# Chunk 0's broadcast rows: half of the partitions by DMA, the other half by copies on two engines

## The chip, the cores and the metric

The kernel runs on one core of a Trainium2 chip. The metric is the time of one execution on the device in microseconds (us); the median of three runs is given. One further execution was recorded by the hardware profiler, and all rows of the trace come from it.

## What is computed

A batch of 512 rows looks up 39 embedding tables (16 numbers each), runs three layers of a compressed interaction network over them, and then a small three-layer perceptron. Cut to what matters:

```python
e = stack([tbl_f[ids[:, f]] for f in range(39)], axis=1)          # 512 x 39 x 16
h = e
for W, b in ((W0, b0), (W1, b1), (W2, b2)):
    z = einsum('bfd,bgd->bfgd', e, h)                              # every field times every row of h
    cur = relu(einsum('bfgd,fgl->bld', z, W) + b[None, :, None])   # 128 channels
    h, direct = cur[:, :64], cur[:, 64:]                           # the last layer: direct = cur
    outs.append(direct)
y = mlp(concat([concat(outs, axis=1).sum(-1), dense_ctx], axis=1))
```

## The kernel before

The batch is cut into 16 chunks of 32 rows, so a chunk has 32 x 16 = 512 columns. GpSimd (POOL) gathers the table rows of a chunk (ten indirect DMAs of up to 128 rows, line 312) into `looked_up`. SyncE (SP) stores them to a scratch tensor in HBM (`store_x`, five DMAs; the first three need only the first five gathers, the last two need all ten) and loads them back in two layouts. `pair_x` (lines 376 to 391) is what layer 0 multiplies: 117 partitions, seven tiles of 512 columns and one more tile that ScalarE (ACT) copies into PSUM as `x_psum`; for chunk 0 it comes in four DMAs, later in three. `field_x` (`load_field_x`, line 393) is what layers 1 and 2 multiply: 20 tiles on 128 partitions, in which every partition of a block holds the same row of fields (a load whose source is read again for each partition). Partitions 0 to 31 and 96 to 127 hold one set of fields, partitions 32 to 95 another. It is loaded in five parts of four tiles, and each part in three blocks: 64 partitions (512 KB), 32 partitions (256 KB), 32 partitions (256 KB). There are two buffers, for even and odd chunks.

All these DMAs go out on SP's one queue, in the order in which SP issues them.

A step of the main loop does layer 1 and layer 2 of chunk c, with layer 0 of chunk c+1 between them. The work of a layer is cut into units of two tiles. VectorE (DVE) makes the product of a unit (`field_x` or `pair_x` times the layer's input in PSUM, line 612). A unit of kind N goes to TensorE (PE) as it is. A unit of kind S or D is split in two: ACT makes a rounded high part (`z_hi`, line 510), then POOL (kind S, line 323) or DVE (kind D, line 621) the rest (`z_lo`), and PE makes three passes with them (line 697). In the order of the program a step's units are layer 1 N S D S N S D S N N, numbered U0 to U9 here, then layer 0 of the next chunk S D S N, U10 to U13, then layer 2, which starts with half a tile, then N and N. Every engine takes the units in this order. After layer 1's last matmul ACT turns its sums into the input of layer 2 (`finish_layer1`); this stands in ACT's order behind the high part of U12.

Before the loop, chunk 0's layer 0 is done alone: four products on DVE (line 681), 14 matmuls on PE (line 731), then `finish_layer0` on ACT, two ACTIVATEs into `hidden1` and one into `direct01`. At the start ACT and DVE also prepare the weights; these lie in the `field_x` buffer of the odd chunks, the other buffer is free from the beginning.

Of the kernel before, what the change touches and what calls it, by code (L numbers as in the profile page):

```python
# [11 lines left out]
CHUNK_B = 32  # L12
# [108 lines left out]
FIRST_PARTS = 2  # L121
PART = 2
FIELD_PARTS = len(LAYER[1]) // PART
assert FIELD_PARTS * PART * UNIT == TILES

# [29 lines left out]
def build(nc, ids, bases, table, w0a, w0b, w1, w2, cin_b, dense, wt1, wt2, wt3, bt1, bt2, out):  # L155
    ctx = ExitStack()
    with ctx:
# [93 lines left out]
        field_x_loaded = [[sem(f"field_x{u}_part{g}_loaded") for g in range(FIELD_PARTS)] for u in range(2)]  # L251
        w_staged = [sem(f"w{layer}_staged") for layer in range(3)]
# [32 lines left out]
        STORE_INC = 5 * 16  # L285
        PAIR_X_INC = 16
# [67 lines left out]
        def _(sp):  # L354
            def store_x(c):

                u, turn = c % 2, c // 2

                def store(first_row, j0, j1, lanes):
                    n = lanes * CHUNK_B  # L360
                    dst = bass.AP(x_dram.tensor, (c * ROWS_X + first_row) * COLS,
                                  [[DIM, n], [LANES * COLS, j1 - j0], [1, DIM]])
                    sp.dma_start(dst, looked_up[0:n, u, j0:j1, :]).then_inc(x_stored[u], 16)  # L363

                sp.wait_ge(gathered_early[u], (turn + 1) * 16 * WRAP_GATHERS)
                store(1, 0, WRAP_GATHERS, LANES)
                store(1 + FIELDS, 0, WRAP_GATHERS, LANES)
                j, lane = divmod(HALF, LANES)
                assert j < WRAP_GATHERS
                dst = bass.AP(x_dram.tensor, c * ROWS_X * COLS, [[DIM, CHUNK_B], [1, DIM]])  # L370
                sp.dma_start(dst, looked_up[lane * CHUNK_B:(lane + 1) * CHUNK_B, u, j, :]).then_inc(x_stored[u], 16)
                sp.wait_ge(gathered_late[u], (turn + 1) * 16 * (GATHERS - WRAP_GATHERS))
                store(1 + WRAP, WRAP_GATHERS, GATHERS - 1, LANES)
                store(1 + (GATHERS - 1) * LANES, GATHERS - 1, GATHERS, LAST_LANES)
# [88 lines left out]
        def _(act):  # L463
# [111 lines left out]
        def _(dve):  # L575
# [62 lines left out]

            def products(s, units):
# [4 lines left out]
                for i, unit in enumerate(units):  # L644
# [19 lines left out]
                    if unit.layer == 1 and within == 0:  # L664
                        dve.wait_ge(field_x_loaded[s.u][part], (s.turn + 1) * FIELD_X_INC)
# [7 lines left out]
            for unit in LAYER[0]:  # L673
# [7 lines left out]
                nc.vector.tensor_tensor(first_z[:, tiles], pair_x[:, tiles], h, ALU.mult).then_inc(first_z_ready, 1)  # L681

# [167 lines left out]
```

## Time and profile before

| | |
|---|---|
| median of 3 runs | 637.13 us (636.8 to 637.63) |
| the profiled execution | 641.3 us, its span from first to last instruction 639.5 us |
| TensorE busy | 598.6 us, 94% of the span |
| VectorE busy | 546.4 us, 85% |
| GpSimd busy | 493.7 us, 77% |
| ScalarE busy | 329.2 us, 51% |

The busy share is an average over stages; the first 76 us differ from all that follows, and the change lies in them.

### The profile page before, as it was taken

Reading aid. Unit: us, or ns where it says so; the run is one execution under the profiler, and the core shown is the slowest. Engines: PE = TensorE matmul, PEld = TensorE weight load, DVE = VectorE, ACT = ScalarE, POOL = GpSimd, SP = SyncE. Lnnn points to the kernel's source line nnn. Section 1 sums busy time; section 2 is a strip of 40 time slices with the busy share of each in tenths; the row PEclk is TensorE's granted clock in tenths of the full one; section 3 lists DMA queues with packets and bytes.
Section 4 is the critical chain, followed back from the end, with each engine's and each line's share of the span. In section 5 each row is a group of like instructions: output and inputs, shape, how many; then the busy total and the mean of one; then the engine's idle time right before and its main releaser. Section 6 shows DMA issues by size and latency. Waiting matters only on the chain.

```text
span 639.5 us, 6292 instructions
## 1 busy us (share of the span) xinstructions
PE 598.6 (94%) x1990; PEld 368.2 (58%) x1990; DVE 546.4 (85%) x526; ACT 329.2 (51%) x382; POOL 493.7 (77%) x307
## 2 busy tenths in 40 slices
PE   0177899999999999999999999999999999999998
PEld 0034556665666666665756666666656666666453
DVE  2246899999999999999999999999999999999530
ACT  4133555556556545555555566455555555554213
POOL 6765789998989898888989898888889884656230
PEclk9988899999999999999999999999999999999899
DMA  6589997989899899789797979788997969902000
GB/s 233 131 232 254 246 253 181 231 196 256 205 245 211 244 233 290 178 234 204 203 230 191 232 193 239 171 226 171 267 195 199 240 167 225 207 8 71 0 1 0
DMA packets 59881, 122.97 MB, mean 192 GB/s; under 512 B 40024, under 2 KB 43096, under 8 KB 47597
## 3 DMA queue, kind: packets, MB, share of 16 engines
q1 hardware_dynamic: 53748, 117.67, 73.0%
q0 software_dynamic: 5120, 1.29, 1.9%
q10 hardware_dynamic: 980, 3.63, 1.6%
q8 instruction: 15, 0.25, 0.2%
q14 instruction: 18, 0.15, 0.1%
HBM read 120.58 MB, written 1.97 MB: 192 GB/s over the span
## 4 chain that ended last, share of the span: by engine, by line
PE 86%; DMA 5%; SPq 3%; POOL 2%; issue 1%; ACT 1%; DVE 1%; ACTq 0%
PE acc L697 81%; DMA pair_x<-x_scratch 4%; PE acc L725 3%; POOL looked_up L312 1%; SPq L399 1%; PE zp L779 1%; SPq L363 1%; ACT z_hi L510 1%; DVE z L612 1%; PE spare L739 1%; DVE whole L612 0%; PE x_psum L739 0%; PE acc L739 0%; PE hidden L739 0%; DMA bases_sb<-in_bases 0%
## 5 line engine op out<-in xcount | busy, mean ns | idle before, releaser
L323 POOL TENSOR_TENSOR z_lo<-z,z_hi 128x1024 fp32r<-128x1024 f32 x142 | 339.9, 2395 | 84.5 <-ACT z_hi L510 82.1
L697 PE MATMUL acc<-whole,w_whole 128*128 128x512 f32 (+1 forms) x542 | 254.3, 604 | 0.0
L510 ACT ACTIVATE z_hi<-z 128x1024 fp32r<-128x1024 f32 x142 | 150.4, 1059 | 189.3 <-DVE z L612 152.0
L312 POOL DMA_INDIRECT looked_up<-in_table,rows_all x160 | 153.1, 957 | 33.0 <-issue 25.4
L697 PE MATMUL acc<-z_hi,w_hi 128*128 128x512 f32 (+1 forms) x442 | 170.5, 467 | 2.4 <-ACT z_hi L510 2.4
L612 DVE TENSOR_TENSOR whole<-field_x,hidden 128x1024 f32<-128x1024 f32 x144 | 163.7, 1155 | 10.3 <-ACT hidden L488 5.6
L697 PEld LDWEIGHTS acc<-whole,w_whole 128*128 128x128 f32 (+1 forms) x542 | 102.6, 192 | 106.5 <-issue 100.2
L697 PE MATMUL acc<-z_lo,w_hi 128*128 128x512 f32 (+1 forms) x442 | 139.7, 397 | 4.3 <-DVE z_lo L621 4.1
L697 PE MATMUL acc<-z_hi,w_lo 128*128 128x512 f32 (+1 forms) x442 | 138.2, 394 | 0.0
L612 DVE TENSOR_TENSOR z<-field_x,hidden 128x1024 f32<-128x1024 f32 x112 | 135.9, 1214 | 0.0
L697 PEld LDWEIGHTS acc<-z_hi,w_hi 128*128 128x128 f32 (+1 forms) x442 | 84.0, 190 | 53.0 <-issue 34.4
L697 PEld LDWEIGHTS acc<-z_lo,w_hi 128*128 128x128 f32 (+1 forms) x442 | 81.7, 189 | 29.2 <-POOL z_lo L323 6.5
L621 DVE TENSOR_TENSOR z_lo<-zp,z_hi 128x1024 fp32r<-128x1024 f32 (+1 forms) x79 | 96.2, 1217 | 0.0
L697 PEld LDWEIGHTS acc<-z_hi,w_lo 128*128 128x128 f32 (+1 forms) x442 | 83.5, 189 | 18.7
L510 ACT ACTIVATE z_hi<-zp 128x1024 fp32r<-128x1024 f32 (+1 forms) x79 | 81.1, 1026 | 17.9 <-DVE zp L612 7.7
L612 DVE TENSOR_TENSOR zp<-field_x,hidden 128x1024 f32<-128x1024 f32 x64 | 78.3, 1224 | 2.3 <-DMA field_x<-x_scratch 1.8
L488 ACT ACTIVATE hidden<-acc,cin_b_sb 64x512 f32<-64x512 f32 x64 | 41.6, 650 | 55.9 <-PE acc L697 41.5
L488 ACT ACTIVATE direct<-acc,cin_b_sb 64x512 f32<-64x512 f32 (+1 forms) x48 | 32.9, 686 | 19.7 <-PE acc L725 18.9
L612 DVE TENSOR_TENSOR z<-pair_x,x_psum 117x1024 f32<-117x1024 f32 x30 | 36.4, 1213 | 0.0
L731 PE MATMUL acc<-field_x 117*128 117x512 f32 x14 | 8.9, 808 | 29.2 <-DVE field_x L681 29.2
L595 DVE TENSOR_TENSOR half<-field_x,hidden 64x512 f32<-64x512 f32 x16 | 10.9, 679 | 27.2 <-ACT hidden L488 27.2
L627 DVE TENSOR_REDUCE sums<-direct 128x32 f32<-128x512 f32 x32 | 20.4, 676 | 10.0 <-ACT direct L488 10.0
(46 smaller groups left out, 143.4 us busy)
## 6 DMA issues: line engine op xcount, KB each, us to landing
field_x<-x_scratch SPq DMA_DIRECT2D x80, 512.0 KB, 10.0
field_x<-x_scratch SPq DMA_DIRECT2D x160, 256.0 KB, 11.9
pair_x<-x_scratch SPq DMA_DIRECT2D x15, 1170.0 KB
pair_x<-x_scratch SPq DMA_DIRECT2D x17, 468.0 KB
pair_x<-x_scratch SPq DMA_DIRECT2D x16, 234.0 KB
field_x<-in_w ACTq DMA_DIRECT2D x2, 1280.0 KB, 9.3
looked_up<-in_table,rows_all POOLq DMA_INDIRECT x160, 8.2
x_scratch<-looked_up SPq DMA_DIRECT2D x32, 40.0 KB, 11.7
```

The source lines that it names most:

```text
L312: pool.indirect_dma_start(looked_up[0:n, u, j], None, table, bass.IndirectOffsetOnAxis(ap=rows_all[0:n, at:at + 1], axis=0),).then_inc((ga ...
L323: nc.gpsimd.tensor_tensor(z_lo[at, LO.slot(s.c, unit), 0:unit.n], z[at, Z.slot(s.c, unit), 0:unit.n], z_hi[at, HI.slot(s.c, unit), 0:unit. ...
L363: sp.dma_start(dst, looked_up[0:n, u, j0:j1, :]).then_inc(x_stored[u], 16)
L488: return nc.scalar.activation(dst, src, ACT.Relu, bias=bias)
L510: nc.scalar.activation(z_hi[at, slot, 0:unit.n], src, ACT.Copy).then_inc(hi_ready, 1)
L595: nc.vector.tensor_tensor(half[:], field_x[0:HIDDEN, s.u, 0], hidden2[0:HIDDEN], ALU.mult).then_inc(half_ready, 1)
L612: nc.vector.tensor_tensor(dst, x, h, ALU.mult).then_inc(ready, 1)
L621: nc.vector.tensor_tensor(z_lo[at, LO.slot(s.c, unit), 0:unit.n], zp[at, ZP.slot(s.c, unit), 0:unit.n], z_hi[at, HI.slot(s.c, unit), 0:uni ...
L627: nc.vector.tensor_reduce(out=sums[:, k, cols], in_=src.rearrange("p (b d) -> p b d", d=DIM), axis=AX.X, op=ALU.add).then_inc(summed, 1)
L697: done = nc.tensor.matmul(dst, w[at, k], v[at, k], start=start and k == 0, stop=stop and k == unit.n - 1)
L725: nc.tensor.matmul(acc_of(2, s)[:], w_half[:], half[:], start=False, stop=True).then_inc(half_used, 1)
L731: done = nc.tensor.matmul(first_acc[:], staged[0][:, t], first_z[:, t], start=t == 0, stop=t == TILES0 - 1)
```

## The change

For chunk 0 alone, DMAs bring `field_x` to partitions 0 to 31 (named LOW) and 32 to 63 (HIGH), one block of 32 partitions and 256 KB for each of the five parts. ACT or DVE copy each block to the partitions that hold the same fields: LOW from 0 to 31 to 96 to 127, HIGH from 32 to 63 to 64 to 95. ACT makes eight of the ten copies (32 partitions x 2048 numbers), DVE two. Three of the blocks (LOW of parts 0, 1 and 2) are issued before the `pair_x` loads of layer 0; HIGH of part 0 waits for the second group of `pair_x` instead of the last. Layer 1's products of chunk 0 wait for the copies instead of the loads. Nothing changes for the other chunks.

```diff
+LOW, HIGH = (0, 96, 0), (32, 64, 1 + HALF)
+FIRST_COPIES = {"ACT": ((LOW, 0), (LOW, 1), (LOW, 2), (HIGH, 1), (LOW, 3), (HIGH, 3), (LOW, 4), (HIGH, 4)),
+                "DVE": ((HIGH, 0), (HIGH, 2))}
+ACT_COPIES = (1, 2, 1, 1)
+ACT_COPIES_BEHIND = (2, 3, 4)
...
+        def first_block(block, part, at):
+            t0 = part * PART * UNIT
+            return field_x[at:at + 32, 0, t0:t0 + PART * UNIT]
...
+            def load_first(of, part):
+                dst = first_block(of, part, of[0])
+                src = bass.AP(x_dram.tensor, (of[2] + part * PART * UNIT) * COLS,
+                              [[0, 32], [1, PART * UNIT * COLS]])
+                sp.dma_start(dst.rearrange("p t c -> p (t c)"), src).then_inc(first_loaded[of, part], 16)
...
-            store_x(0)
+            store_early(0)
+            sp.wait_ge(x_stored[0], EARLY_INC)
+            load_first(LOW, 0)
+            store_late(0)
+            load_first(LOW, 1)
+            load_first(LOW, 2)
             sp.wait_ge(x_stored[0], STORE_INC)
             for part in range(2):
                 load_pair_x(0, part)
-            sp.wait_ge(first_rest_loaded, PAIR_X_INC)
-            for part in range(FIELD_PARTS):
-                load_field_x(0, 0, part)
-                if part == FIRST_PARTS - 1:
-                    store_x(1)
+            store_early(1)
+            sp.wait_ge(pair_x_loaded[1], PAIR_X_INC)
+            load_first(HIGH, 0)
+            load_first(HIGH, 1)
+            store_late(1)
+            load_first(HIGH, 2)
+            for part in range(3, FIELD_PARTS):
+                load_first(LOW, part)
+                load_first(HIGH, part)
...
+            def first_copy(n):
+                for _ in range(n):
+                    of, part = next(copies)
+                    act.wait_ge(first_loaded[of, part], 16)
+                    nc.scalar.activation(first_block(of, part, of[1]), first_block(of, part, of[0]), ACT.Copy
+                                         ).then_inc(first_copied_act, 1)
+            first_copy(ACT_COPIES[0])
             x_to_psum(0)
+            first_copy(ACT_COPIES[1])
+            first_copy(ACT_COPIES[2])
             act.wait_ge(first_z_used, 1)
             finish_layer0(0, first_acc)
+            first_copy(ACT_COPIES[3])
             for s in STEPS:
                 for i, unit in enumerate(s.units()):
                     high_part(s, unit)
+                    if s.c == 0 and i in ACT_COPIES_BEHIND:
+                        first_copy(1)
...
-                        dve.wait_ge(field_x_loaded[s.u][part], (s.turn + 1) * FIELD_X_INC)
+                        if s.c == 0:
+                            wait_first(part)
+                        else:
+                            dve.wait_ge(field_x_loaded[s.u][part], (s.turn + s.u) * FIELD_X_INC)
...
+            for of, part in FIRST_COPIES["DVE"]:
+                dve.wait_ge(first_loaded[of, part], 16)
+                nc.vector.tensor_copy(first_block(of, part, of[1]), first_block(of, part, of[0])
+                                      ).then_inc(first_copied_dve, 1)
```

SP's order of DMAs from its first one, before the change (`x_scratch<-looked_up` are the stores, `32x2048` and `64x2048` the blocks of `field_x`):

```order
L363 DMA x_scratch<-looked_up 128x5x16 [waits gathered_early0]
L363 DMA x_scratch<-looked_up 128x5x16
L371 DMA x_scratch<-looked_up 32x16
L363 DMA x_scratch<-looked_up 128x4x16 [waits gathered_late0]
L363 DMA x_scratch<-looked_up 96x16
L390 DMA pair_x<-x_scratch 117x1x512 [waits x_stored0]
L379 DMA pair_x<-x_scratch 117x1x1024 x2
L379 DMA pair_x<-x_scratch 117x1x1536
L399 DMA field_x<-x_scratch 64x2048 [waits first_rest_of_pair_x_loaded]
L399 DMA field_x<-x_scratch 32x2048 x2
```

The same stretch of SP's order after the change:

```order
L389 DMA x_scratch<-looked_up 32x16
L430 DMA field_x<-x_scratch 32x2048 [waits x_stored0]
L378 DMA x_scratch<-looked_up 128x4x16 [waits gathered_late0]
L378 DMA x_scratch<-looked_up 96x16
L430 DMA field_x<-x_scratch 32x2048 x2
L414 DMA pair_x<-x_scratch 117x1x512 [waits x_stored0]
L403 DMA pair_x<-x_scratch 117x1x1024 x2
L403 DMA pair_x<-x_scratch 117x1x1536
L378 DMA x_scratch<-looked_up 128x5x16 [waits gathered_early1]
L378 DMA x_scratch<-looked_up 128x5x16
L389 DMA x_scratch<-looked_up 32x16
L430 DMA field_x<-x_scratch 32x2048 [waits pair_x_part1_loaded]
```

One block now stands between the stores and two between the stores and `pair_x`; chunk 1's first stores moved ahead of the rest of the blocks.

ACT's order from `x_psum` of chunk 0 on, before the change (`hidden` and `direct` are `finish_layer0`; the four `z_hi` are those of U1, U2, U3 and U5):

```order
L496 ACTIVATE x_psum<-pair_x 117x512 [waits x_f_loaded]
L488 ACTIVATE hidden<-acc,cin_b_sb 64x512 [waits first_z_used]
L488 ACTIVATE hidden<-acc,cin_b_sb 64x512
L488 ACTIVATE direct<-acc,cin_b_sb 64x512
L510 ACTIVATE z_hi<-z 128x1024 [waits z_ready]
L510 ACTIVATE z_hi<-zp 128x1024 [waits zp_ready]
L510 ACTIVATE z_hi<-z 128x1024 [waits z_ready]
L510 ACTIVATE z_hi<-z 128x1024 [waits z_ready,split_used]
```

And after it, from the copy that stands behind `x_psum` and the two ahead of `finish_layer0`:

```order
L591 ACTIVATE field_x<-field_x 32x2048 [waits field_x0_of_chunk0_rows0_part2_loaded]
L591 ACTIVATE field_x<-field_x 32x2048 [waits field_x0_of_chunk0_rows32_part1_loaded]
L529 ACTIVATE hidden<-acc,cin_b_sb 64x512 [waits first_z_used]
L529 ACTIVATE hidden<-acc,cin_b_sb 64x512
L529 ACTIVATE direct<-acc,cin_b_sb 64x512
L591 ACTIVATE field_x<-field_x 32x2048 [waits field_x0_of_chunk0_rows0_part3_loaded]
L551 ACTIVATE z_hi<-z 128x1024 [waits z_ready]
L551 ACTIVATE z_hi<-zp 128x1024 [waits zp_ready]
L591 ACTIVATE field_x<-field_x 32x2048 [waits field_x0_of_chunk0_rows32_part3_loaded]
L551 ACTIVATE z_hi<-z 128x1024 [waits z_ready]
L591 ACTIVATE field_x<-field_x 32x2048 [waits field_x0_of_chunk0_rows0_part4_loaded]
L591 ACTIVATE field_x<-field_x 32x2048 [waits field_x0_of_chunk0_rows32_part4_loaded]
```

Four copies now stand between `finish_layer0` and the high part of U5 (the next row), and HIGH of part 1 stands ahead of `finish_layer0`.

## Rows read from the trace of the kernel before

**Rows 1.** The page: its first line, and the gathers (xcount | busy, mean ns | idle before).
```profile
span 639.5 us, 6292 instructions
...
L312 POOL DMA_INDIRECT looked_up<-in_table,rows_all x160 | 153.1, 957 | 33.0 <-issue 25.4
```

**Rows 2.** Stretches: length, then busy us (instructions) of PE, PEld, DVE, ACT, POOL, granted clock, DMA share, GB/s.
```profile
29.00:38.20 9.20, 8.92 (x14) 3.59 (x14) 3.12 (x4) 0.01 (x1) 6.88 (x8) 1.00 0.71 194
38.20:76.00 37.80, 28.60 (x79) 16.57 (x79) 25.26 (x24) 15.79 (x18) 22.67 (x15) 0.86 0.97 247
76.00:630.00 554.00, 553.87 (x1884) 345.74 (x1883) 510.84 (x484) 301.88 (x335) 444.55 (x262) 0.99 0.78 192
```

**Rows 3.** Waits from 38 to 76 us: who waited for what, us in total, times, longest.
```profile
DVE whole L612 <- DMA field_x<-x_scratch: 4.8, 2, 2.9
```

**Rows 4.** Timeline, 52 to 73 us: start, us, engine, line, operation, [idle before <-releaser].
```profile
52.74 2.36 POOL L323 TENSOR_TENSOR z_lo<-z,z_hi 128x1024 fp32r<-128x1024 f32 x1 [3.82 <-ACT z_hi L510]
...
56.23 2.39 POOL L323 TENSOR_TENSOR z_lo<-z,z_hi 128x1024 fp32r<-128x1024 f32 x1
...
59.59 0.62 PE L697 MATMUL acc<-z_hi,w_hi 128*128 128x512 f32 x2
...
60.51 0.61 PE L697 MATMUL acc<-z_lo,w_hi 128*128 128x512 f32 x2
...
65.90 1.23 DVE L612 TENSOR_TENSOR zp<-pair_x,x_psum 117x1024 f32<-117x1024 f32 x1 [4.68 <-DMA pair_x<-x_scratch]
...
68.30 0.85 PE L697 MATMUL acc<-z_hi,w_hi 117*128 117x512 f32 x2 [2.36 <-ACT z_hi L510]
...
72.96 3.60 PE L697 MATMUL acc<-whole,w_whole 117*128 117x512 f32 x8
```

**Rows 5.** The stretch after that wait of PE, columns as in rows 2.
```profile
70.00:72.00 2.00, 1.97 (x5) 1.58 (x6) 2.00 (x3) 1.30 (x2) 1.85 (x1) 0.50 0.76 199
```

**Rows 6.** Stretches of a 64-partition block and of two 32-partition blocks of field_x.
```profile
33.90:35.50 1.60, 1.60 (x4) 0.60 (x4) 0.05 (x1) 0.00 (x0) 1.04 (x2) 1.00 0.98 384
35.70:38.20 2.50, 2.45 (x6) 0.76 (x4) 0.00 (x0) 0.01 (x1) 1.89 (x3) 1.00 1.04 236
```

**Rows 7.** Stretches around chunk 0's stores and first load, columns as in rows 2.
```profile
16.60:18.00 1.40, 0.00 (x0) 0.00 (x0) 0.44 (x2) 0.92 (x4) 1.10 (x2) 1.00 0.08 6
...
19.40:20.40 1.00, 0.00 (x0) 0.00 (x0) 0.00 (x0) 0.00 (x0) 0.74 (x1) 1.00 0.51 47
20.40:22.40 2.00, 0.00 (x0) 0.00 (x0) 0.00 (x0) 0.00 (x0) 1.65 (x2) 1.00 0.07 8
22.40:24.00 1.60, 0.00 (x0) 0.00 (x0) 0.00 (x0) 0.00 (x0) 1.17 (x2) 1.00 0.84 164
```

**Rows 8.** Timeline, 18 to 40 us, columns as in rows 4.
```profile
18.64 0.91 SPq L363 DMA_DIRECT2D x_scratch<-looked_up  x2
...
20.72 0.99 SPq L390 DMA_DIRECT2D pair_x<-x_scratch  x1
...
29.23 8.92 PE L731 MATMUL acc<-field_x 117*128 117x512 f32 x14 [29.23 <-DVE field_x L681]
29.95 1.22 DVE L681 TENSOR_TENSOR field_x<-pair_x,x_psum 117x1024 f32<-117x1024 f32 x1 [0.87 <-DMA pair_x<-x_scratch]
...
32.12 3.74 SPq L399 DMA_DIRECT2D field_x<-x_scratch  x6
...
39.52 0.69 ACT L488 ACTIVATE direct<-acc,cin_b_sb 64x512 f32<-64x512 f32 x1
39.53 1.22 DVE L612 TENSOR_TENSOR whole<-field_x,hidden 128x1024 f32<-128x1024 f32 x1 [5.58 <-ACT hidden L488]
```

**Rows 9.** Groups by form, 0 to 76 us: out<-in, shapes, xcount | busy us, mean ns.
```profile
L510 ACT ACTIVATE z_hi<-z 128x1024 fp32r<-128x1024 f32 x5 | 5.3, 1057 | 9.6 <-DVE z L612 9.4
L584 DVE TENSOR_TENSOR w_lo<-field_x,w_hi 128x256 fp32r<-128x256 f32 x11 | 3.9, 421 | 3.9 <-ACT w_whole L484 3.9
L484 ACT ACTIVATE w_hi<-field_x 128x256 fp32r<-128x256 f32 x11 | 3.7, 400 | 0.0
```

More of the change, by code:

```diff
@@ L118, in free @@
         return self.done(c, u) - self.slots
-FIRST_PARTS = 2
 PART = 2
@@ L251, in build @@
         field_x_loaded = [[sem(f"field_x{u}_part{g}_loaded") for g in range(FIELD_PARTS)] for u in range(2)]
+        first_loaded = {(block, part): sem(f"field_x0_of_chunk0_rows{block[0]}_part{part}_loaded")
+                        for block in (LOW, HIGH) for part in range(FIELD_PARTS)}
+        first_copied_act = sem("first_copied_act")
+        first_copied_dve = sem("first_copied_dve")
         w_staged = [sem(f"w{layer}_staged") for layer in range(3)]
@@ L285, in build @@
         STORE_INC = 5 * 16
+        EARLY_INC = 3 * 16
         PAIR_X_INC = 16
@@ L354, in _, with store, store_early @@
         def _(sp):
[L355 to L367, printed above, removed]
+            def store(c, first_row, j0, j1, lanes):
+                n = lanes * CHUNK_B
+                dst = bass.AP(x_dram.tensor, (c * ROWS_X + first_row) * COLS,
+                              [[DIM, n], [LANES * COLS, j1 - j0], [1, DIM]])
+                sp.dma_start(dst, looked_up[0:n, c % 2, j0:j1, :]).then_inc(x_stored[c % 2], 16)
+            def store_early(c):
+                u = c % 2
+                sp.wait_ge(gathered_early[u], (c // 2 + 1) * 16 * WRAP_GATHERS)
+                store(c, 1, 0, WRAP_GATHERS, LANES)
+                store(c, 1 + FIELDS, 0, WRAP_GATHERS, LANES)
                 j, lane = divmod(HALF, LANES)
@@ L371, in store_x, with store_late @@
                 sp.dma_start(dst, looked_up[lane * CHUNK_B:(lane + 1) * CHUNK_B, u, j, :]).then_inc(x_stored[u], 16)
-                sp.wait_ge(gathered_late[u], (turn + 1) * 16 * (GATHERS - WRAP_GATHERS))
-                store(1 + WRAP, WRAP_GATHERS, GATHERS - 1, LANES)
-                store(1 + (GATHERS - 1) * LANES, GATHERS - 1, GATHERS, LAST_LANES)
+            def store_late(c):
+                sp.wait_ge(gathered_late[c % 2], (c // 2 + 1) * 16 * (GATHERS - WRAP_GATHERS))
+                store(c, 1 + WRAP, WRAP_GATHERS, GATHERS - 1, LANES)
+                store(c, 1 + (GATHERS - 1) * LANES, GATHERS - 1, GATHERS, LAST_LANES)
+            def store_x(c):
+                store_early(c)
+                store_late(c)
             def load_tiles(c, t0, t1, loaded):
@@ L542, in finish_layer2 @@
                 relu(direct2[:], acc_of(2, s)[:], cin_b_sb[:, 2:3]).then_inc(drained[2], 1)
+            copies = iter(FIRST_COPIES["ACT"])
+            def first_copy(n):
[5 more added lines that the diff above has]
+            first_copy(ACT_COPIES[0])
             x_to_psum(0)
+            first_copy(ACT_COPIES[1])
+            first_copy(ACT_COPIES[2])
             act.wait_ge(first_z_used, 1)
             finish_layer0(0, first_acc)
+            first_copy(ACT_COPIES[3])
             for s in STEPS:
@@ L637, in sum_layer2, with wait_first @@
                 sum_components(1, c, direct2[:], summed2)
+            def wait_first(part):
+                for copied, by in ((first_copied_act, "ACT"), (first_copied_dve, "DVE")):
+                    made = [k for k, (_, p) in enumerate(FIRST_COPIES[by]) if p == part]
+                    if made:
+                        dve.wait_ge(copied, made[-1] + 1)
             def products(s, units):
```

## The prediction, made before the result

> **What bounds the kernel now.** I read the page's first line, then a table of stretches, then the waits of the one stretch with holes in it, then the timeline there. The span is 639.5 us [rows 1], the execution 641.3 us: 1.8 us lie around the span. From 76 us to 630 us TensorE (PE) is busy 553.87 of 554.00 us [rows 2]. So whatever brings PE to the state it has at 76 us earlier should take as much off the end. Between 38.2 and 76 us it is different: PE is busy 28.60 of 37.80 us, and at a mean granted clock of 0.86 of full speed, while the DMA engines are 0.97 busy [rows 2]. In that stretch VectorE (DVE) waits 4.8 us for blocks of `field_x` [rows 3], and then 4.68 us for chunk 1's `pair_x`, which comes at 65.90 [rows 4]. That last wait is the one that costs. Everything of chunk 0 stands ahead of it in SP's queue. The high part of U11 comes late with it, PE idles 2.36 us before 68.30 [rows 4], and afterwards the granted clock is 0.50, the lower of its two levels (1.2 GHz, not 2.4) [rows 5]: U11 and U12 take from 68.30 to 72.96, 4.66 us, where U7, a unit of the same three passes, took 1.37 us (59.59 to 60.51, and one more pass of 0.46, a third of that) [rows 4].
>
> **What the change moves, part by part.**
>
> *The bytes.* A part of `field_x` was 1024 KB in three blocks; now it is 512 KB in two. The price of a block: while a 64-partition block went, the queue moved 384 GB/s; while two 32-partition blocks went, 236 [rows 6]. So 256 KB takes 262144/236 = 1.11 us in the narrow form, not the 0.68 us that half a wide block would. Before, a part took 524288/384 + 2 x 1.11 = 3.59 us, 18.0 for five; after, 2.22 us, 11.1 for five. 6.9 us of queue time go, fewer than the 9 that half would be. The Trainium skill speaks against halving the bytes like this: the page "SBUF — State Buffer", section "Door 1: The DMA port swizzle", has partitions 0 to 63 reach only 8 of 16 ports, some 218 GB/s. By that a block is 1.20 us and the sum below loses 0.2 us; by half a wide block it would gain 0.9. The narrow rows agree with the rule.
>
> *Layer 0 of chunk 0 starts later.* The early stores' packets are gone by 16.6 (6 GB/s from there on) [rows 7], so SP's new wait is over at about 17.0 and LOW 0 issued by 17.6, before the late stores at 18.64 [rows 8]; the wait holds up nothing. A load's packets start 1.7 us after its issue (20.72, and 22.4 by the stretches) [rows 7, 8], so LOW 0 moves from 18.7 to 19.8. The late stores moved from 19.4 on [rows 7], so they end 0.4 later, and `pair_x` is issued at 21.1. LOW 1 and LOW 2 are issued behind the stores, 19.6 to 20.7, and move from 21.3 to 23.5. `pair_x` would be ready at 22.8; it starts at 23.5 instead of 22.4. Layer 0 is **1.1 us later**. Bounds: 0.4 (the two blocks fit into the time between issue and packets), and 3.7 (0.4 plus three blocks, all in the way).
>
> *The copies.* The trace has no 2048-wide instruction of ACT. 256 numbers take 400 ns and 1024 take 1057 [rows 9], 0.86 ns each more, so 2048 take 1.94 us; below, 1.6 with no fixed part left, above, 2.4. On DVE 256 take 421 ns [rows 9] and 1024 1.22 us [rows 8], so a copy is 2.3 us, at most. Two of them, 4.6 us, stand in the 5.58 us in which DVE waits for `hidden1` [rows 8]; HIGH 2 is in by about 38, and layer 1 starts at 39.53 + 1.1 = 40.6. With HIGH 2 that late its copy ends at 40.3. That cover leaves 0.3 us, so they cost nothing. ACT's first three copies lie in the time in which it waits for PE. The fourth, HIGH 1, stands ahead of `finish_layer0`, so all of ACT and layer 1 is queued behind its load. SP issues it behind two more waits: chunk 1's first five gathers (the fifteenth in all; at 957 ns each [rows 1] and up to 0.3 between them they are out by 25), and the second `pair_x` group (29.95 [rows 8] plus 1.1). In the queue it stands behind the last `pair_x` group, landed at 32.12 [rows 8] plus 1.1, its packets gone some 0.3 earlier (as the stores' were at 20.4 when SP went on at 20.72 [rows 7, 8]), and behind chunk 1's early stores: 1312 short rows, where the late ones' 608 took 1.0 us at a share of 0.51 [rows 7], so 1.1 us. From 34.0 on HIGH 0 and HIGH 1 take 2.2: landed at 36.5, copied by 38.5. PE ends layer 0 at 29.23 + 8.92 + 1.1 = 39.25 [rows 8]. A margin of 0.8 us.
>
> *Layer 1 of chunk 0.* No product waits for a load now: HIGH 4 is in by about 43 (HIGH 1 plus five blocks, 5.6 us, and the late stores' 0.5). Instead ACT is the chain. Its last `direct` ends at 39.52 + 0.69 + 1.1 = 41.3 [rows 8]. Then, in order, copy LOW 3, high parts of U1 and U2, HIGH 3, U3, LOW 4, HIGH 4, U5: four copies of 1.94 and four high parts of 1.06 [rows 9] are 12.0 us, so U5 is rounded at 53.3. In the trace of before POOL began U5's rest at 52.74 and U7's 3.49 later, with a gather between [rows 4]. So: 53.3 + 3.5 + 2.4 = 59.2, and PE's last pass of U7 starts at 59.3, against 60.51 [rows 4]. Layer 1 itself gains just **1.2 us**; copies take nearly all that the missing loads give. (Before, POOL was done at 58.62, yet PE came to that pass at 60.51: U6's rest, which stands ahead of it in PE's order, is DVE's, and on DVE it stands behind the product that waited for part 4. Now U8 goes at 52.2, and U6's rest at 54.4.)
>
> *Behind layer 1.* `pair_x` of chunk 1 is issued at about 36.5, packets follow HIGH 4 at 43, its 1872 KB at 236 GB/s need 8.1 us: landed by 52. HIGH 4 is copied at 52.2, and U8, U6's rest, U9 and U10, 1.22 us each [rows 8], stand ahead of U11 on DVE, so it comes at 57.1 at the earliest. The 4.68 us wait [rows 4] is gone with 5 us to spare. PE goes from layer 1 into layer 0 with no hole: **2.4 us** [rows 4]. If the clock stays at its upper level, as it did in U7, U11 and U12 need 2 x 1.37 = 2.74 instead of 4.66: **1.9 us**. PE ends U9 at 59.3 + 0.5 + 3.4 = 63.2 (eight matmuls, as the 3.6 us at 72.96 [rows 4]), DVE goes on with layer 2 1.4 us later, as it did at 39.53, and PE needs its first products at 59.3 + 5.4 (to U10's end, as before) + 2.7 + 0.9 (U13) = 68.3: covered by 3 us.
>
> Sum: 1.2 + 2.4 + 1.9 = 5.5 us (the 1.1 us of layer 0's delay is inside the first term). The profiled execution would go from 641.3 to 635.8; the median of the runs lies 4.2 us below that execution, and I take the same difference from it: 637.13 - 5.5 = **631.6 us**. From 76 us on nothing eats it: PE is full there, and chunk 1's `field_x`, issued behind its `pair_x`, comes forward by more than the engines do.
>
> **The rivals.** A change of 0.2%, 1.3 us, is about what a measurement of this kernel can tell from none.
>
> *Layer 0 pays for all three blocks.* 3.7 us instead of 1.1: 634.2. For it: the three stand ahead of `pair_x` in one queue. Against: the queue moved 8 GB/s from 20.4 to 22.4 [rows 7], so two of the blocks fall into an empty stretch. A late HIGH 1 would do the same: each us beyond its margin of 0.8 delays layer 1 by one.
>
> *The clock drops all the same.* PE has holes of 1 to 1.5 us in layer 1, where it waits for POOL. If the granted clock falls to 0.50 behind one of them as it did at 70 us [rows 5], 1.9 us are not won: 633.5.
>
> *More is won.* Copies of 1.6 us bring U5 forward by 1.4 us, a delay of 0.4 by another 0.7: 629.5.
>
> *Slower.* The copies become the wait. Four of them lie on the chain to U5, so each us on the price of one costs 4 us at the end. The 5.5 us are lost at 1.94 + 1.4 = 3.3 us a copy, and at 4 us a copy the time is 637.13 - 5.5 + 8.2 = 639.8. For it: reading one quarter of the partitions and writing another is in no row as a copy. Against: ACT's `direct` does just that, it reads partitions 64 to 127 and writes 0 to 63, and its 512 numbers took 0.69 [rows 8], while 0.40 + 256 x 0.86 ns [rows 9] would be 0.62.
>
> *No change.* What is won comes back, because chunk 2's last gathers, which go out behind POOL's rest of U7, hold SP's late stores and through them chunk 1's last parts of `field_x`. Against: that gather goes out at about 59 and those parts land by about 72, while DVE wants them after 85. 637.
>
> **How the numbers follow.** The forecast 0.60, with its own range 630.2 to 632.9; layer 0 pays for all, 0.13; the clock drops, 0.10; more is won, 0.07; slower, 0.06; no change, 0.04. Faster by more than 0.2%: 0.60 + 0.13 + 0.10 + 0.07 = 0.90; the same 0.04; slower 0.06. The range runs from 629.4 (more is won) to 634.3 (layer 0 pays for all) and leaves out the last two cases.
>
> **What would show it.** Right: PE's first matmul at 30.3, not 29.23; ACT's 32x2048 copies at 1.94 us; no wait of DVE for a DMA after 40 us; the last pass of U7 at 59 to 60; no hole of PE before U11, and a clock of 1.00 there; PE full from 60 us on. Wrong: `finish_layer0` waiting for HIGH 1's load; copies over 3 us; a wait for `pair_x` of chunk 1; a granted clock of 0.50 between 60 and 70 us; a hole of PE later than 76 us.

## The result, and the profile after the change

The changed kernel takes **634.48 us** (median of 11 runs, 632.89 to 636.98) against 637.71 us (11 runs) of the kernel before: ratio 0.9938, 95% interval 0.9921 to 0.9955, so 2.9 to 5.0 us less. The forecast had the sign and the mechanism behind layer 1 right; the time lies 0.2 us above the top of its range (the ratio puts it inside: 0.9938 x 637.13 = 633.2). The experiments show that the saved bytes, which it named as the cause, do bring chunk 1's `pair_x` forward, but that the three early blocks bring it forward far enough without them, and without a copy.

The profiled execution took 634.63 us. The page's first line and a table of stretches (length, busy us and instructions of PE, PEld, DVE, ACT, POOL, then granted clock, DMA share, GB/s; compare [rows 1, 2, 5, 6]):

```profile
span 632.8 us, 6298 instructions
```

```profile
39.60:44.80 5.20, 2.50 (x5) 0.97 (x6) 5.09 (x5) 4.76 (x6) 0.34 (x1) 0.96 0.98 201
38.20:76.00 37.80, 32.18 (x97) 19.23 (x96) 31.54 (x29) 28.15 (x28) 27.65 (x17) 0.91 0.90 225
76.00:630.00 554.00, 554.00 (x1883) 344.55 (x1882) 505.64 (x480) 298.93 (x332) 440.67 (x260) 1.00 0.76 188
60.00:70.00 10.00, 9.54 (x31) 5.60 (x31) 7.25 (x9) 5.01 (x7) 9.03 (x7) 1.00 0.60 155
```

PE is busy 3.6 us longer between 38.2 and 76 us than before [rows 2], at a clock of 0.91 instead of 0.86, and it runs at the upper level where it had 0.50 [rows 5]. From 76 us on it is full in both. The timeline of the same kernel, which answers to [rows 4, 8] (start, us, engine, line, operation, [idle before <-releaser]; line 591 is ACT's copies, 752 DVE's):

```profile
36.60 1.50 POOL L331 DMA_INDIRECT looked_up<-in_table,rows_all  x1 [0.30 <-issue]
36.76 1.22 DVE L752 COPY field_x<-field_x 32x2048 f32<-32x2048 f32 x1
36.87 1.91 ACT L591 ACTIVATE field_x<-field_x 32x2048 f32<-32x2048 f32 x1 [7.17 <-DMA field_x<-x_scratch]
39.07 1.31 ACT L529 ACTIVATE hidden<-acc,cin_b_sb 64x512 f32<-64x512 f32 x2 [0.29 <-PE acc L803]
...
41.12 1.91 ACT L591 ACTIVATE field_x<-field_x 32x2048 f32<-32x2048 f32 x1
...
45.51 1.91 ACT L591 ACTIVATE field_x<-field_x 32x2048 f32<-32x2048 f32 x1
...
48.52 3.85 ACT L591 ACTIVATE field_x<-field_x 32x2048 f32<-32x2048 f32 x2
...
52.39 1.06 ACT L551 ACTIVATE z_hi<-z 128x1024 fp32r<-128x1024 f32 x1
52.40 1.22 DVE L668 TENSOR_TENSOR whole<-field_x,hidden 128x1024 f32<-128x1024 f32 x1 [1.19 <-ACT field_x L591]
...
53.52 2.38 POOL L342 TENSOR_TENSOR z_lo<-z,z_hi 128x1024 fp32r<-128x1024 f32 x1 [2.57 <-ACT z_hi L551]
...
57.79 1.22 DVE L668 TENSOR_TENSOR zp<-pair_x,x_psum 117x1024 f32<-117x1024 f32 x1
...
59.49 0.73 PE L769 MATMUL acc<-z_lo,w_hi 128*128 128x512 f32 x2 [0.53 <-POOL z_lo L342]
...
64.87 0.61 PE L769 MATMUL acc<-z_hi,w_hi 117*128 117x512 f32 x2
...
67.76 0.73 PE L769 MATMUL acc<-z_lo,w_hi 117*128 117x512 f32 x2 [0.46 <-POOL z_lo L342]
68.33 3.60 PE L769 MATMUL acc<-whole,w_whole 117*128 117x512 f32 x8
```

The reader is to see three things. ACT goes from copy to high part to copy without a gap from 43.3 to 54 us, and U8 on DVE (52.40) and U5's rest on POOL (53.52) wait for it: the copies are the chain of layer 1. U11's product (57.79) no longer waits for `pair_x`, and PE has no hole before U11 (64.87). The eight matmuls at the end of step 0's layer 0 start at 68.33 instead of 72.96 [rows 4]: 4.63 us won.

That start is kept. The `half` product of step 1 comes at 100.19 us instead of 105.29, and that of step 15 at 594.40 instead of 599.41: 5.1 us, then 5.0, with 35.3 us a step in both. What follows step 15 differs between the two profiled executions (40.1 us to the end of the span before, 38.4 after): the granted clock dips near 600 us in most profiles, for longer in some. So below each profile is judged by its **lead**, how much earlier the `half` product of step 1 comes than before's 105.29, beside the time of its runs. Before's profile is one execution, 3.6 us above the median of its eleven runs, and over the thirteen kernels below the lead is on average 0.7 us larger than what the ratio gives. So the leads serve to compare these kernels with one another; against the kernel before they may all be that much too large.

### The profile page after: what moved, and what is told of

It reads as the page before. It is cut to its first block, busy times and chain, and to the rows that moved or that the text cites. A ratio compares the mean times of both kernels' runs of the same rounds, so it can differ in the third digit from the quotient of the medians.

```text
span 632.8 us, 6298 instructions
## 1 busy us (share of the span) xinstructions
PE 594.8 (94%) x1990; PEld 367.0 (58%) x1990; DVE 548.7 (87%) x528; ACT 344.1 (54%) x390; POOL 495.3 (78%) x307
## 4 chain that ended last, share of the span: by engine, by line
PE 89%; POOL 6%; issue 2%; DMA 2%; DVE 0%; ACT 0%; SPq 0%; ACTq 0%; POOLq 0%
PE acc L769 83%; POOL looked_up L331 4%; PE acc L797 3%; POOL z_lo L342 2%; PE zp L851 1%; DMA looked_up<-in_table,rows_all 1%; DMA field_x<-x_scratch 1%; PE x_psum L811 0%; PE acc L811 0%; PE spare L811 0%; PE hidden L811 0%; DMA bases_sb<-in_bases 0%; PE hidden L856 0%; DVE field_x L752 0%; DVE z L668 0%
## 5 line engine op out<-in xcount | busy, mean ns | idle before, releaser
L769 PE MATMUL acc<-whole,w_whole 128*128 128x512 f32 (+1 forms) x542 | 251.6, 598 | 0.0
```

The source lines that it names most:

```text
L769: done = nc.tensor.matmul(dst, w[at, k], v[at, k], start=start and k == 0, stop=stop and k == unit.n - 1)
```

## The experiments

Each was timed beside the kernel before, e1 to e4, e5 to e8 and e9 to e12 on three different chips; the ratio is to the runs of before on the same chip, so compare ratios between these groups, not medians. The eight matmuls are those above (before 72.96, changed kernel 68.33).

| kernel | median us (runs) | ratio, 95% | lead us | eight matmuls |
|---|---|---|---|---|
| changed kernel | 634.48 (11) | 0.9938, 0.9921 to 0.9955 | 5.10 | 68.33 |
| e1 the same again | 634.30 (11) | 0.9931, 0.9911 to 0.9952 | 5.35 | 68.08 |
| e2 one copy more | 636.50 (12) | 0.9967, 0.9944 to 0.9990 | 2.67 | 70.54 |
| e3 two copies on DVE | 636.15 (12) | 0.9955, 0.9934 to 0.9976 | 3.36 | 70.08 |
| e4 `pair_x` behind | 634.69 (7) | 0.9935, 0.9906 to 0.9965 | 4.49 | 68.81 |
| e5 `pair_x` late | 643.65 (8) | 1.0052, 1.0028 to 1.0076 | -2.09 | 75.12 |
| e6 HIGH 3 on POOL | 634.94 (12) | 0.9933, 0.9908 to 0.9959 | 6.17 | 67.28 |
| e7 no early blocks | 639.11 (12) | 0.9996, 0.9979 to 1.0013 | 1.56 | 71.88 |
| e8 no copies | 632.39 (6) | 0.9884, 0.9853 to 0.9914 | 7.05 | 66.02 |
| e9 early copies alone | 631.56 (6) | 0.9872, 0.9839 to 0.9905 | 8.68 | 63.82 |
| e10 late blocks by DMA | 631.53 (4) | 0.9865, 0.9827 to 0.9903 | 8.35 | 65.11 |
| e11 no copies, none early | 637.87 (12) | 0.9976, 0.9951 to 1.0002 | 2.04 | 70.48 |
| e12 no copies, SP as before | 632.86 (6) | 0.9898, 0.9866 to 0.9929 | 7.13 | 65.40 |

**e1, the changed kernel unchanged.**

> The changed kernel once more, beside the others of this call. Theory A (the queue): about 4 to 5 us come off, of which 1 us is layer 1 of chunk 0 (now limited by ACT's copies) and the rest the hole of PE and the low clock that followed chunk 1's late pair_x. Theory B (layer 1): they come off because DVE no longer waits for blocks of field_x in layer 1, and neither ACT's copies nor the arrival of chunk 1's pair_x set anything. Both expect a ratio to the kernel before of 0.992 to 0.995, and PE's eight matmuls of U13 and layer 2 to start within 0.7 us of 68.3.

The ratio repeats. The lead differs by 0.25 us, and so does the start: layer 0 ended at 38.05 us here, at 39.03 in the profile above. From this one repeat I take leads to be good to some half a us.

**e2, an extra copy in ACT's chain.**

```
+                    if (of, part) == (LOW, 4):
+                        nc.scalar.activation(unread[:], first_block(of, part, of[0])[:, 0:3], ACT.Copy)
```

> One more ACT copy of 32x1536 numbers, which nothing reads, ahead of the copy of LOW 4. It costs ACT about 1.5 us. A: the high part of U5 comes 1.5 us later, PE's last pass of U7 at about 61.0 instead of 59.5, and the whole is 1.5 us (0.24%) slower than the changed kernel. B: ACT has that time, less than 0.3 us.

The extra instruction took 1.47 us, U5's rounding came at 54.53 (52.39 without it), and the lead fell by 2.4 us. Part of that is not the extra copy: in this execution HIGH 1 landed late, its copy ran from 37.62 to 39.53, and `hidden` waited for it 0.9 us after PE was done (38.65). U6's passes (58.87 to 61.43) ran at the lower clock, behind a wait of PE for POOL of 1.26 us. What is shown: a copy more in this chain is paid in full, and HIGH 1's margin of 0.3 us in the profile above is none.

**e3, LOW 4's and HIGH 4's copies on DVE, ahead of U8.**

```
-                "DVE": ((HIGH, 0), (HIGH, 2))}
+                "DVE": ((HIGH, 0), (HIGH, 2), (LOW, 4), (HIGH, 4))}
```

> The two copies of part 4 go from ACT to DVE, ahead of DVE's product U8. A: the high part of U5 is ready 3 us earlier, POOL's rest of U7 ends 2.1 us earlier, PE's last pass of U7 starts at 57.4 and the whole is about 2 us (0.3%) faster than the changed kernel. B: DVE is what layer 1 runs on and gets two copies of 1.2 us more, one of which fell into a wait: no gain, up to 1.2 us slower than the changed kernel.

ACT's part of the expectation held (U5 rounded at 49.63), but it was slower than the changed kernel by 1.7 us of lead (0.6 of it because layer 1 began later in this execution, at 41.54). The timeline of DVE and POOL:

```profile
49.38 4.71 POOL L342 TENSOR_TENSOR z_lo<-z,z_hi 128x1024 fp32r<-128x1024 f32 x2 [0.59 <-ACT z_hi L551]
...
51.84 4.58 DVE L698 COPY field_x<-field_x 32x2048 f32<-32x2048 f32 x2
54.23 2.31 POOL L331 DMA_INDIRECT looked_up<-in_table,rows_all  x1
56.45 1.22 DVE L668 TENSOR_TENSOR whole<-field_x,hidden 128x1024 f32<-128x1024 f32 x1
```

Two copies, which took 1.22 us each elsewhere, took 4.58: the first 3.33, beside POOL's rest, which ran till 54.09, and the second 1.22. The gather then took 2.31 us beside the second copy, 0.95 alone. By these rows a DVE copy and POOL's work hold each other up. The Trainium skill, "SBUF — State Buffer", section "Who interferes with whom", states a rule of this kind: a DVE copy in a two-port mode and GpSimd lock each other out of a shared pair of ports for a whole instruction. The rows agree with it in the delays; they do not show the mode or the ports.

**e4, chunk 1's `pair_x` issued behind three parts of chunk 1's `field_x`.**

```
-            for part in range(2):
-                load_pair_x(1, part)
...
                 if part == STORE_BEHIND:
+                    for k in range(2):
+                        load_pair_x(1, k)
```

> The changed kernel with chunk 1's pair_x issued behind the first three parts of chunk 1's field_x (3 MB, some 12 us of the queue) instead of ahead of them, so that it lands at about 66 us, as late as in the kernel before. A: DVE's product U11 waits till then again, PE gets its hole of 2 us or more before U11 and a granted clock of 0.50 behind it, PE's eight matmuls start at about 72 instead of 68.3, and 3.5 to 4.6 us of the gain are gone. B: at most 1 us slower than the changed kernel.

A miss in its premise: U11's product came at 61.44 us, not 66, so it tells little of the theories. It does show room: the product came 3.65 us later than in the changed kernel, DVE waited 2.14 us for it, and PE still had no hole before U11, because U8's and U9's eight matmuls (3.6 us) and U10 stand ahead of it.

**e5, the same, and behind U9's product.**

```
+                    sp.wait_ge(*made(STEPS[0], LAYER[1][-1]))
                     for k in range(2):
                         load_pair_x(1, k)
```

> The changed kernel with pair_x of chunk 1 asked for as late as before: behind parts 0 to 2 of chunk 1's field_x and behind U9's product (56.7 us), so that U11's part lands at about 66 us. The copies and layer 1 of chunk 0 stay as they are. Theory A (4.3 us of the gain come from pair_x arriving early, which takes the hole ahead of U11 away and keeps the upper clock): U11 begins at 67 to 69 us instead of 64.9, the eight matmuls of step 0 at 71.5 to 73 instead of 68.3, and the time is 3 to 4.6 us over the changed kernel's 634.4 (637.5 to 639). Rival B (the gain is the bytes that layer 1 no longer waits for; pair_x only happened to come with it): at most 1 us over the changed kernel.

PE and DVE in the timeline:

```profile
62.70 1.22 DVE L668 TENSOR_TENSOR z<-pair_x,x_psum 117x1024 f32<-117x1024 f32 x1 [6.48 <-issue]
...
65.12 0.73 PE L769 MATMUL acc<-z_hi,w_hi 117*128 117x512 f32 x2 [2.02 <-ACT z_hi L551]
...
68.03 1.23 DVE L668 TENSOR_TENSOR zp<-pair_x,x_psum 117x1024 f32<-117x1024 f32 x1 [4.11 <-DMA pair_x<-x_scratch]
...
70.43 1.22 PE L769 MATMUL acc<-z_hi,w_hi 117*128 117x512 f32 x2 [1.65 <-ACT z_hi L551]
```

The whole gain is gone and more: 7.2 us of lead. More than expected, because here U10 was held too (62.70; its `x_psum` came at 59.56), so PE has holes of 2.02, 1.24 and 1.65 us, and U11's passes run at the lower clock (1.22 us for a pair of matmuls that take 0.61 at 64.87 above). Theory A holds: the time is lost when chunk 1's `pair_x` comes late. Why it came early is another question.

**e6, HIGH 3's copy on POOL,** which idles from 39.4 to 44.5 us.

```
+            for of, part in FIRST_COPIES["POOL"]:
+                pool.wait_ge(first_loaded[of, part], 16)
+                nc.gpsimd.tensor_copy(first_block(of, part, of[1]), first_block(of, part, of[0])
+                                      ).then_inc(first_copied_pool, 1)
```

> HIGH 3's copy goes from ACT to GpSimd, which idles from 39.4 to 44.5 us in the changed kernel; ACT's chain of copies is one copy (1.91 us) shorter. Theory A (ACT's copies are the chain that sets the end of layer 1): U5's rounding comes at 50.5 instead of 52.4, U7's last pass on PE at 57.6 to 58.3 instead of 59.5, the eight matmuls 1.2 to 1.9 us earlier, and the time is about 632.7 (631.8 to 633.5), provided that GpSimd's copy takes no more than the 2.4 us of its subtractions (half as many elements per instruction, twice as long a row). Rival B (GpSimd's copy is slow, over 4 us, or holds up DVE): U1's rest is late by 2 us or more, and the time is equal to or above the changed kernel's.

POOL's copy took 1.88 us (44.58 to 46.46; it had to wait for the last gathers to land). U1's rest was 2.1 us later for it, U5's rounding 2.5 us earlier (49.88), the eight matmuls 1.05 us earlier. About 1.2 us of the 2.5 is that `hidden` came earlier in this execution (37.89 instead of 39.07); against e1, which is closer (38.09), U5's rounding is 2.2 us earlier and the matmuls 0.8. The lead grew by 0.8 us over e1, less than the 1.2 that A gave at the least, and the ratios (0.9933 against 0.9931) don't show it. So ACT's chain to U5 is confirmed, and a gain in time is not shown.

**e7, LOW 0 to 2 behind chunk 0's `pair_x`.** ACT makes all three of their copies behind `x_psum`.

```
-            sp.wait_ge(x_stored[0], EARLY_INC)
-            load_first(LOW, 0)
             store_late(0)
-            load_first(LOW, 1)
-            load_first(LOW, 2)
...
                 load_pair_x(0, part)
+            for part in range(3):
+                load_first(LOW, part)
```

> The three early blocks LOW 0 to 2 go out behind chunk 0's pair_x instead of ahead of it; everything else stays, and ACT copies all three behind x_psum. Theory A (the early blocks cost layer 0 about 1 us and buy three blocks of the queue for layer 1): layer 0 ends at about 38.2 us instead of 39.0, but HIGH 1 lands 2 to 3 us later and ACT, with three copies ahead of it, ends it at 41 to 42 instead of 38.8, so layer 1 begins 2 to 3 us later; the time is 1.5 to 3 us over the changed kernel's. Rival C (what the early blocks buy they cost again in layer 0): within 0.7 us of the changed kernel's.

```profile
35.47 7.44 ACT L589 ACTIVATE field_x<-field_x 32x2048 f32<-32x2048 f32 x4 [10.69 <-DMA field_x<-x_scratch]
42.93 1.31 ACT L527 ACTIVATE hidden<-acc,cin_b_sb 64x512 f32<-64x512 f32 x2
...
44.28 1.22 DVE L666 TENSOR_TENSOR whole<-field_x,hidden 128x1024 f32<-128x1024 f32 x1 [1.10 <-ACT hidden L527]
...
61.34 1.22 DVE L666 TENSOR_TENSOR zp<-pair_x,x_psum 117x1024 f32<-117x1024 f32 x1
...
68.42 0.61 PE L767 MATMUL acc<-z_hi,w_hi 117*128 117x512 f32 x2
...
71.88 3.60 PE L767 MATMUL acc<-whole,w_whole 117*128 117x512 f32 x8
```

With halved bytes and all copies but without the early blocks, nothing is left of the gain (ratio 0.9996): some 4 us are lost against the changed kernel, more than the 1.5 to 3 that A gave. They are lost ahead of layer 1, and not behind it. PE ended layer 0 at 38.14 us, as early as before, and ACT came to `hidden` 4.8 us later, behind four copies; HIGH 1, the last of these blocks, landed at 39.80 instead of 36.85. So layer 1 began at 44.28 instead of 40.93. From there on it goes as in the changed kernel: no product waits for a load, U11's (61.34) finds its `pair_x`, which had landed at 56.05, PE has no hole before U11, and U11 and U12 take 3.46 us (68.42 to 71.88) as there. The halved bytes alone bring `pair_x` in time. (A load's landing is the last update of its semaphore in the trace.)

**e8, the changed kernel's order without copies:** each block goes by DMA to all of its 64 partitions, so no byte is saved.

```
-                              [[0, 32], [1, PART * UNIT * COLS]])
+                for first, end in (((0, 32), (96, P)) if of is LOW else ((32, 96),)):
...
-                    nc.scalar.activation(first_block(of, part, of[1]), first_block(of, part, of[0]), ACT.Copy
-                                         ).then_inc(first_copied_act, 1)
```

> The order of the changed kernel without the halved bytes: each LOW and HIGH is loaded by DMA to all of its 64 partitions and no engine copies. Theory A (the gain is the halved bytes, which bring field_x early enough and pair_x of chunk 1 forward): pair_x(0) is 1 to 2 us later than in the changed kernel, HIGH 4 lands at about 52 us instead of 44.9, pair_x of chunk 1 lands at 64 us or later again, and the time is that of the kernel before or above it (636.5 to 641). Rival D (the order, with the early blocks and without the wait for the whole of pair_x, is the gain, since no engine loses time to copies): 633 to 635.

This overturned theory A, so far as it says that the gain needs the halved bytes. DVE's waits from 40 to 66 us (who waited for what, us in total, times, longest), and its timeline with PE's:

```profile
DVE whole L666 <- ACT hidden L530: 4.9, 1, 4.9
DVE zp L666 <- DMA pair_x<-x_scratch: 2.2, 1, 2.2
```

```profile
32.12 8.28 PE L795 MATMUL acc<-field_x 117*128 117x512 f32 x14 [32.12 <-DVE field_x L744]
...
41.78 1.22 DVE L666 TENSOR_TENSOR whole<-field_x,hidden 128x1024 f32<-128x1024 f32 x1 [4.89 <-ACT hidden L530]
...
58.28 3.59 PE L761 MATMUL acc<-whole,w_whole 128*128 128x512 f32 x8
58.72 1.23 DVE L666 TENSOR_TENSOR zp<-pair_x,x_psum 117x1024 f32<-117x1024 f32 x1 [2.15 <-DMA pair_x<-x_scratch]
```

The three early blocks, now of full size, hold layer 0 back by 2.6 us (32.12 instead of 29.50), and layer 1 starts 0.85 us later than in the changed kernel. But no product waits for `field_x`, ACT rounds U5 at 49.88, PE is busy all of 50 to 70 us, and U11's product at 58.72 is early enough. Beside the early blocks the halved bytes are not what the gain needs, and their copies cost 2 us of lead more than they give.

**e9 and e10, copies only ahead of layer 1.** In e9 ACT copies LOW 0 to 2 alone; in e10 also HIGH 1, and DVE HIGH 0 and 2. All other blocks go by DMA to all of their partitions.

```
-FIRST_COPIES = {"ACT": ((LOW, 0), (LOW, 1), (LOW, 2), (HIGH, 1), (LOW, 3), (HIGH, 3), (LOW, 4), (HIGH, 4)),
-                "DVE": ((HIGH, 0), (HIGH, 2))}
+FIRST_COPIES = {"ACT": ((LOW, 0), (LOW, 1), (LOW, 2)), "DVE": ()}
```

and in e10

```
+FIRST_COPIES = {"ACT": ((LOW, 0), (LOW, 1), (LOW, 2), (HIGH, 1)), "DVE": ((HIGH, 0), (HIGH, 2))}
```

> Only LOW 0 to 2 are copied (by ACT, which idles then); HIGH 0 to 4, LOW 3 and LOW 4 go by DMA to all of their partitions, in the changed kernel's order. Theory F (from the run without copies: what gains is the order on SP's queue, and the copies cost time wherever an engine has them in line with layer 1): layer 0 ends at 39.0 as in the changed kernel, HIGH 4 lands at 47 to 48 us, layer 1 runs without a wait for field_x, the eight matmuls of step 0 begin at 64.5 to 65.5 us (68.3 in the changed kernel, 66.0 without copies), and the time is 630.5 to 632, under both. Theory A (the halved bytes are what gains): with seven blocks of the ten as long as before, field_x and pair_x are late again and the time is over the changed kernel's 634.4.

> As the changed kernel, but LOW 3, HIGH 3, LOW 4 and HIGH 4 go by DMA to all of their partitions: ACT's four copies inside layer 1 are gone, the six ahead of it (four of ACT, two of DVE) stay. Theory F: U5's rounding comes at about 50 us instead of 52.4 and U8 does not wait for ACT; HIGH 4 lands at 48 to 49 us; the eight matmuls begin at 65.5 to 66.5 us and the time is 631.5 to 633. Theory A: HIGH 4 lands over 3 us later, U8 waits for it instead of for ACT, and pair_x is later; the time is the changed kernel's or above.

Both came out as theory F has it, the matmuls of both somewhat earlier. The timeline of e9:

```profile
29.60 8.00 PE L810 MATMUL acc<-field_x 117*128 117x512 f32 x14 [29.60 <-DVE field_x L755]
...
38.99 1.22 DVE L672 TENSOR_TENSOR whole<-field_x,hidden 128x1024 f32<-128x1024 f32 x1 [4.15 <-ACT hidden L533]
...
55.35 3.59 PE L776 MATMUL acc<-whole,w_whole 128*128 128x512 f32 x8
57.22 1.23 DVE L672 TENSOR_TENSOR zp<-pair_x,x_psum 117x1024 f32<-117x1024 f32 x1 [3.44 <-DMA pair_x<-x_scratch]
```

Layer 0 starts as in the changed kernel (29.60), since the early blocks are narrow, and U8's and U9's matmuls come at 55.35 instead of 60.06. These two are the fastest found: their intervals (up to 0.9905 and 0.9903) end below those of the changed kernel (from 0.9921, and 0.9911 in e1). Between them, and against e8, the runs decide nothing. The copies of e10 are not all free: DVE's copy of HIGH 2 held layer 1 till 40.89, though `hidden` was done at 39.70.

**e11, no copies and no early blocks; e12, no copies, early blocks, but SP's later waits and stores as before the change.**

In e11 each LOW goes out behind its HIGH:

```
-            sp.wait_ge(x_stored[0], EARLY_INC)
-            load_first(LOW, 0)
             store_late(0)
-            load_first(LOW, 1)
-            load_first(LOW, 2)
...
             load_first(HIGH, 0)
+            load_first(LOW, 0)
             load_first(HIGH, 1)
+            load_first(LOW, 1)
             store_late(1)
             load_first(HIGH, 2)
+            load_first(LOW, 2)
```

and in e12

```
-            store_early(1)
-            sp.wait_ge(pair_x_loaded[1], PAIR_X_INC)
+            sp.wait_ge(first_rest_loaded, PAIR_X_INC)
             load_first(HIGH, 0)
             load_first(HIGH, 1)
-            store_late(1)
+            store_x(1)
```

> No copies, and no early blocks either: the ten blocks follow chunk 0's pair_x part by part (HIGH 0, LOW 0, HIGH 1, LOW 1, then the late stores of x, and so on), sent as soon as the second part of pair_x is there. What is left of the change is that SP waits for less of pair_x and that the stores of chunk 1 are split. Theory G (these two are the gain): layer 0 ends at 38.2 us again, layer 1 waits at most 1 us in all for field_x, pair_x of chunk 1 lands by 60 us, and the time is within 1 us of the 632.4 without copies. Theory H (the early blocks are what gains): layer 1 waits 2 us or more for field_x at parts 1 and 2, and the time is 634.5 or above.

> No copies; LOW 0 to 2 early, but from there SP waits and stores as before the change: for the whole of pair_x, then HIGH 0 and HIGH 1, then all five stores of chunk 1 (their wait for the late gathers held SP from 38.8 to 42.0 us before), then the rest. Theory H (the early blocks are the gain): the time is within 1 us of the 632.4 without copies. Theory G (the split stores and the shorter wait are the gain): HIGH 2 goes out at about 42 instead of 36.4, pair_x of chunk 1 at about 46 instead of 40.3 and lands at 61 to 63 us, PE has a hole ahead of U11, and the time is 634.5 to 637.5.

Theory H holds in both. DVE's waits from 40 to 66 us in e11:

```profile
DVE whole L665 <- ACT hidden L529: 5.5, 1, 5.5
DVE zp L665 <- DMA pair_x<-x_scratch: 3.9, 1, 3.9
DVE whole L665 <- DMA field_x<-x_scratch: 3.2, 2, 2.1
DVE zp L665 <- DMA field_x<-x_scratch: 1.1, 2, 0.7
```

Without the early blocks DVE waits 4.3 us for `field_x` again, `pair_x` comes at 63.88, and the lead is 2 us, with a ratio whose interval reaches 1. With them, SP's old waits and stores cost nothing that shows (e12: 7.13, e8: 7.05).

## Why the prediction was right, and where it was not

The four kernels with and without each half of the change, by lead (and ratio):

| | early blocks | none early |
|---|---|---|
| halved bytes and copies | 5.1, 5.35 (0.9938, 0.9931) | 1.56 (0.9996) |
| all by DMA | 7.05 (0.9884) | 2.04 (0.9976) |

Each row says that the early blocks gain 3.5 to 5 us; each column says that halving the bytes of all ten blocks, with the copies where they stand here, gains no time, and beside the early blocks it costs 2 us. Only the three early blocks seem better halved (e9 over e8: 1.6 us of lead, which the runs don't resolve).

The arrival of `pair_x` tells another story. The part of it that U11 waits for landed at these times (before: 65.88):

| | early blocks | none early |
|---|---|---|
| halved bytes and copies | 53.85 | 56.05 (e7) |
| all by DMA | 58.70 (e8) | 63.86 (e11) |

*The step that failed* is the one from bytes to time. "6.9 us of queue time go" is borne out: halving brings `pair_x` 4.9 us forward beside the early blocks and 7.8 us without them, and it landed at 53.85 where 52 was forecast. But an arrival at 58.70 leaves PE no hole before U11 either (e8; nor did 61.41 in e4). So beside the early blocks the halved bytes buy an arrival that nothing waits for, and the copies that they need make ACT the chain of layer 1.

The early blocks were booked as a cost alone ("Layer 0 is 1.1 us later"). They bring `pair_x` 2.2 and 5.2 us forward, and where the blocks are copied they let layer 1 begin 3.35 us earlier (e7). The DMA engines were nearly idle between stores and first load [rows 7]; from 16.6 to 24 us their share was 0.29 before, 0.68 in the changed kernel, 0.74 in e8. Three LOW blocks moved there stand no longer between layer 0 and chunk 1's `pair_x`. I had shown that stretch to be empty and used it only to make a delay small.

Each of the two means thus brings `pair_x` in time alone; the time differs by what the copies hold up. A kernel with halved bytes, no early blocks and copies that do not stand ahead of `finish_layer0` was not run, so whether the halved bytes alone can gain time stays open.

*Bytes.* A narrow block was put at 1.11 us. Behind HIGH 2 (39.66), LOW 3 to HIGH 4 landed at 40.93, 42.52, 43.52 and 44.85: 1.3 us each. The stretch in which they move stands first in the table above; that of e8's full blocks is

```profile
42.20:49.80 7.60, 6.65 (x11) 3.57 (x12) 7.60 (x8) 3.40 (x4) 4.32 (x3) 0.56 1.01 262
```

With the engines as busy (0.98 and 1.01), blocks into partitions 0 to 63 alone move 201 GB/s, blocks into all 128 move 262. So half the bytes save a third of the queue's time. My 236 was read from blocks into partitions 0 to 31 and 96 to 127. The figure of the Trainium skill, "SBUF — State Buffer", section "Door 1: The DMA port swizzle", that the prediction weighed, some 218 GB/s for partitions 0 to 63, is nearer to the 201.

*Layer 0's delay:* 1.1 us forecast; PE ended it 0.9 us later in one profile of the changed kernel and 0.1 us earlier in e1's. The term is smaller than what executions differ by. Three blocks of full size cost 2.3 us (e8, 40.40 instead of 38.15), so "layer 0 pays for all three blocks" (3.7 us) is nearer to what wide ones do.

*Copies.* ACT's took 1.91 us (1.94), DVE's 1.22, inside its bound of 2.3. HIGH 1 landed at 36.85 (36.5) and its copy ended 0.3 us ahead of PE (0.8); in e2 it was late. DVE's copies did not quite "cost nothing": HIGH 2 landed at 39.66 instead of about 38, its copy ended at 40.90, and layer 1 began at 40.93, half a us after `hidden` was done. "Copies take nearly all that the missing loads give" was too kind: without ACT's four copies inside layer 1 (e10) the lead is 3 us larger.

*Layer 1.* U5's rounding was put at 53.3, its end came at 53.45; U7's last pass at 59.3, it came at 59.49. Won: 1.02 us instead of 1.2.

*Behind layer 1.* The hole is gone (2.4 us) and the clock held, as forecast. U11 and U12 took 3.46 us (64.87 to 68.33) instead of 2.74: U12's last pass waited for POOL's rest. This 0.7, with 0.2 of layer 1, is 5.5 against 4.63 at the eight matmuls.

*The sum.* 5.5 us were forecast; the profile's lead is 5.0 to 5.35, the ratios give 4.0 (2.9 to 5.0) and, in e1, 4.4 us (3.1 to 5.7), and the two medians are 3.2 us apart. Of the 2.9 us from 631.6 to 634.48, 0.6 is the starting point: the kernel before ran at 637.13 in the three runs shown and at 637.71 in the eleven. The other 2.3 is won less than forecast; the trace accounts for 0.9 of it, at the eight matmuls, and the rest is not explained. The rivals "the clock drops", "slower" and "no change" did not happen.

## What to carry to other kernels

Before a transfer is made smaller, look for a stretch in which the queue is empty and put it there: three blocks sent early were enough here, and halving the bytes beside them brought the data still earlier without gaining time. A copy by a compute engine in place of bytes of DMA is free only on an engine that waits at that time; when it stands in line with the work that follows, it is a new chain. A change that works by two means at once needs the two by two table, of the arrival as well as of the time: here each half alone brought `pair_x` in time, and what set the time was what the copies held up.

## What the runs showed of the hardware that was not expected

- A DVE copy of 32x2048 fp32 took 1.22 us, as long as a product of 128x1024 with half as many numbers in a partition. Beside it a POOL gather took 1.50 us instead of 0.95, and in e3 2.31; there a copy beside POOL's rest took 3.33. ACT's copies beside POOL's and DVE's work took 1.91 us throughout, and POOL's own copy of the block 1.88.
- DMA into partitions 0 to 63 alone: 201 GB/s at a share of 0.98; into all: 262 at 1.01; the block of 64 partitions from 32 to 95 of the kernel before: 384 at 0.98 [rows 6].
- A late `pair_x` is covered for longer than I had counted: DVE waited 3.44 us for it in e9, and PE had no hole before U11.
- Over the 30 us from 576 on the mean granted clock was 0.89 to 1.00 in the profiles here; the time from step 15's `half` product to the end of the execution varied between 39.9 and 41.9 us, whatever the kernel did at its start. I did not look for the cause.
